# Two of 20 score blocks of a group by way of VectorE and GpSimd: a linear attention kernel on eight cores

## The chip, the cores and the metric
One Trainium2 chip, all 8 of its cores, each running the same program on a window of its own. The time is that of the slowest core, in device microseconds (us). No core talks to another.

## The reference, cut to what matters
The model is a chain of four stages: linear attention with a Taylor feature map, a gated recurrence, four mixing layers and a feed-forward net, with layer norms between. The change lies in the first, on input of 4 batches of 1024 tokens by 128 channels:

```python
def taylor_feature_map(x):                      # x: 16 features of one of 16 heads
    x2 = x[..., :, None] * x[..., None, :]
    return concatenate([ones, x / RRD, diag(x2) / (RD * R2), off(x2) / RD], axis=-1)
q, k = taylor_feature_map(q), taylor_feature_map(k)
kv = cumsum(k[..., None, :] * v[..., :, None], axis=2)
y = einsum('bhtD,bhtdD->bhtd', q, kv)
z = cumsum(k, axis=2)
y = y / (sum(q * z, axis=-1, keepdims=True) + EPS)
x = layernorm(x + y @ Wo.T)
```

The inner product of two such feature vectors is 1 + s + s*s/2 for s the scaled product of the plain features, which is ((1 + s)^2 + 1)/2. So the kernel makes scores 1 + s on TensorE, squares them, and adds the 1 elsewhere.

## The kernel before
**Groups.** Attention runs over 16 groups g: 4 batches b, and in each 4 groups of 4 heads (`gi` = 0 to 3). A group has 1024 keys in 8 tiles of 128, taken in the order `TILE_ORDER = (0, 7, 1, 6, 2, 5, 3, 4)` as steps i = 0 to 7, and 1024 queries in two halves a = 0, 1 of 512. Only queries at or behind a key tile count. That gives 20 blocks m (`BLOCKS`, L216): 0 to 3 for i = 0 (half 0: 0, 1; half 1: 2, 3), 4 for i = 1, 5 and 6 (half 0, 384 wide) and 7 and 8 for i = 2, 9 for i = 3, 10 (half 0, 256 wide, all four heads, 1024 elements) and 11, 12 for i = 4, 13 and 14 (384 wide) for i = 5, 15 (half 0, 128 wide, all four heads, 512 elements) and 16, 17 for i = 6, 18 and 19 for i = 7. A block of full width holds two heads, a narrow one four.

**A block's way.** `score` (TensorE, L394) multiplies into one of three PSUM slots. `square` (ScalarE, L494) reads the slot and writes the square to `probs`, a ring of four buffers, one for each step i. `mask` (VectorE, L601) treats the 12 blocks on the diagonal in place: it adds 1 to the 128 columns on the diagonal and multiplies them with `causal`, another tensor in SBUF, which zeroes what must not count. `add_step` (TensorE, L420) multiplies step (i, a) with the values and adds into the PSUM tile `sums`; `sums_out` (VectorE) takes the sums of a half to SBUF when all its steps are in.

**Waits.** Every engine runs its own list in a fixed order and waits on counting semaphores. A slot is free for its third next user when the square of its block is done (`slot_free`, L257). The users of slots are the blocks and the jobs of `jobs_after` (L243): the projection for the next batch ("parts", behind block 10 of each group of the first three batches), the output projection ("out", behind block 4) and a transpose ("turn", behind block 18), both only in the last group of a batch but the first: g = 7, 11, 15. After a projection ScalarE writes a high half, VectorE a low half (`low`), SyncE takes both to DRAM, and they come back as rows for later groups; a high half waits until the one that stood in its buffer has gone to DRAM.

**The order of VectorE and TensorE** is written out by hand in two functions called `group`. Beside masks VectorE has, in g = 7, 11, 15, the steps of a layer norm (`norm_step`: sum, statistics, moments, normalise) for the batch before; "normalise" waits for 1/deviation, which GpSimd makes as a power (`one_over_deviation`, L116). In the groups with gi = 1 and 2 of every batch but the first it has four divisions each (`divide`: a reciprocal and a product). GpSimd has nothing else to do in this stage than these three powers.

## Time and profile before

| | us |
|---|---|
| median of 3 runs | 624.96 (623.21 to 640.69) |
| the profiled execution, slowest core | 620.83 |
| its span, core 6 | 619.0 |
| spans of the eight cores | 611.2 to 619.0 |
| score groups in core 6, first score to last sums | 33.2 to 357 |
| TensorE, ScalarE, VectorE, GpSimd busy in the span | 534.5, 454.9, 389.9, 140.6 |

The profile is of one execution, on the core that was slowest. Times of instructions are counted from the start of the span. A core's granted clock of TensorE is given as a share of full speed, 1.00 or 0.50.

### The profile page before, as it was taken

Reading aid. Unit: us, or ns where it says so; the run is one execution under the profiler, and the core shown is the slowest. Engines: PE = TensorE matmul, PEld = TensorE weight load, DVE = VectorE, ACT = ScalarE, POOL = GpSimd, SP = SyncE. Lnnn points to the kernel's source line nnn. Section 1 sums busy time; section 2 is a strip of 40 time slices with the busy share of each in tenths; the row PEclk is TensorE's granted clock in tenths of the full one; section 3 lists DMA queues with packets and bytes.
Section 4 is the critical chain, followed back from the end, with each engine's and each line's share of the span. In section 5 each row is a group of like instructions: output and inputs, shape, how many; then the busy total and the mean of one; then the engine's idle time right before and its main releaser. Section 6 shows DMA issues by size and latency. Waiting matters only on the chain. (4 is left out here: it accounts for less than half of the span.)

```text
span 619.0 us, 10558 instructions; the slowest of 8 cores (611.2 to 619.0 us)
## 1 busy us (share of the span) xinstructions
PE 534.5 (86%) x3514; PEld 285.4 (46%) x3514; DVE 389.9 (63%) x985; ACT 454.9 (73%) x743; POOL 140.6 (23%) x175
## 2 busy tenths in 40 slices
PE   4687999999999999989999999984789988985866
PEld 2532333333343333333334345452478877874645
DVE  3413434436575447664665669954689999988565
ACT  2366999999988999989998832422388888885545
POOL 8000000000001000010000102911556656645334
PEclk9967999999999999999999999965699999998788
DMA  7999688878884889757782145000000000000000
GB/s 214 205 176 251 175 115 163 160 154 160 116 174 116 159 128 183 166 120 114 113 135 37 16 118 167 2 0 1 1 1 2 1 1 2 2 2 0 0 2 17
DMA packets 22263, 56.75 MB, mean 92 GB/s; under 512 B 6209, under 2 KB 8642, under 8 KB 21954
## 3 DMA queue, kind: packets, MB, share of 16 engines
q1 hardware_dynamic: 22178, 56.03, 45.6%
q8 instruction: 28, 0.46, 0.4%
q14 instruction: 25, 0.20, 0.1%
q10 hardware_dynamic: 32, 0.07, 0.1%
HBM read 34.84 MB, written 17.04 MB: 84 GB/s over the span
## 5 line engine op out<-in xcount | busy, mean ns | idle before, releaser
L497 ACT ACTIVATE att_probs<-att_slot 128x1024 f32<-128x1024 f32 (+2 forms) x320 | 276.1, 952 | 29.0 <-PE att_slot L405 27.7
L435 PE MATMUL att_sums<-att_probs,att_v_strips 128*32 128x512 f32 (+3 forms) x1536 | 162.4, 504 | 0.0
L405 PE MATMUL att_slot<-att_q_rows,att_k_rows 49*128 49x512 f32 (+3 forms) x768 | 134.4, 413 | 25.8 <-ACT att_probs L497 11.4
L405 PEld LDWEIGHTS att_slot<-att_q_rows,att_k_rows 49*128 49x128 f32 x768 | 64.8, 189 | 153.2 <-ACT att_probs L497 109.9
L605 DVE SCALAR_TENSOR_TENSOR att_probs<-att_probs,att_causal 128x256 f32<-128x256 f32 x192 | 96.0, 511 | 58.4 <-ACT att_probs L497 57.8
L120 POOL TENSOR_TENSOR rec_rstd<-rec_var_eps,rec_neg_half 128x8 f32<-128x8 f32 (+1 forms) x6 | 9.7, 1612 | 383.0 <-DVE rec_var_eps L113 383.0
L518 DVE SCALAR_TENSOR_TENSOR att_lo<-att_slot,att_hi 128x1024 fp32r<-128x1024 f32 x16 | 19.6, 1224 | 62.6 <-ACT att_hi L482 62.6
L435 PEld LDWEIGHTS att_sums<-att_probs,att_v_strips 128*32 128x32 f32 x1536 | 32.4, 109 | 54.9 <-issue 36.3
L579 DVE TENSOR_TENSOR y_strips<-att_sums,att_before 128x512 f32<-128x512 f32 x32 | 21.9, 688 | 37.1 <-PE att_sums L435 37.1
L1255 PE MATMUL mix_ring<-mix_c_xk,mix_from_ck 128*128 128x256 f32 x112 | 28.5, 398 | 6.6 <-DVE mix_c_xk L1564 6.6
L482 ACT ACTIVATE att_hi<-att_slot 128x1024 fp32r<-128x1024 f32 x16 | 16.4, 1025 | 22.2 <-PE att_slot L361 17.5
L1272 PE MATMUL mix_ring<-mix_from_cv,mix_relu 128*128 128x128 f32 x224 | 27.5, 276 | 2.4 <-ACT mix_relu L1415 2.3
L1272 PEld LDWEIGHTS mix_ring<-mix_from_cv,mix_relu 128*128 128x128 f32 x224 | 26.9, 192 | 3.9 <-ACT mix_relu L1415 3.3
L1255 PEld LDWEIGHTS mix_ring<-mix_c_xk,mix_from_ck 128*128 128x128 f32 x112 | 20.6, 194 | 11.7 <-DVE mix_c_xk L1564 9.4
L361 PE MATMUL att_slot<-den,att_wq 128*128 128x512 f32 x32 | 17.6, 676 | 7.0 <-DMA att_wk<-in_wkT 7.0
L833 ACT ACTIVATE rec_gate_forget<-rec_gate_ps_forget,rec_gate_bias 128x512 f32<-128x512 f32 x8 | 5.5, 688 | 24.4 <-PE rec_gate_ps_forget L782 24.4
L597 DVE RECIPROCAL att_weight<-den 128x128 f32<-128x128 f32 x24 | 22.7, 945 | 0.0
L1411 ACT ACTIVATE mix_relu<-mix_ring 128x256 f32<-128x256 f32 x56 | 19.7, 377 | 3.5 <-PE mix_ring L1255 3.5
L1415 ACT ACTIVATE mix_relu<-mix_relu 128x256 f32<-128x256 f32 x56 | 21.9, 420 | 0.4
L1530 DVE TENSOR_SCALAR mix_cm_xn<-stream,mix_cm_moments,mix_cm_rstd 128x128 f32<-128x128 f32 x30 | 18.5, 656 | 1.9 <-POOL mix_cm_rstd L1800 1.1
L1812 POOL TENSOR_TENSOR mix_e_old<-mix_top 128x256 f32<-128x256 f32 x16 | 11.1, 696 | 34.9 <-DVE mix_top L1586 34.9
L1218 PE MATMUL mix_ring<-mix_from_identity,mix_tm_xn 128*128 128x128 f32 x32 | 6.5, 286 | 12.4 <-DVE mix_tm_xn L1530 12.4
(228 smaller groups left out, 880.0 us busy)
## 6 DMA issues: line engine op xcount, KB each, us to landing
att_q_rows<-parts SPq DMA_DIRECT2D x96, 128.0 KB, 4.2
att_k_rows<-parts SPq DMA_DIRECT2D x96, 128.0 KB, 7.0
parts<-att_hi SPq DMA_DIRECT2D x16, 512.0 KB, 3.5
parts<-att_lo SPq DMA_DIRECT2D x16, 512.0 KB, 4.9
den<-in_xT SPq DMA_DIRECT2D x4, 512.0 KB, 8.0
rec_x_in_tok<-in_x SPq DMA_DIRECT2D x4, 512.0 KB, 6.3
num<-y_strips SPq DMA_DIRECT2D x63, 32.0 KB
den<-y_strips SPq DMA_DIRECT2D x63, 32.0 KB
```

The lines of the kernel that those rows point to most:

```text
L405: mm = nc.tensor.matmul(slot[:, to:to + queries.stop - queries.start], k_rows[gi % 2][rows, h, keys], q_rows[gi % 2][rows, h, queries], st ...
L435: mm = nc.tensor.matmul(sums[STRIP * h:STRIP * h + STRIP, from_:to], v_strips[:, j, HPG * gi + h, :], probs[i % RING][:, h, from_ - lo_:to ...
L497: nc.scalar.activation(probs_of(m), scores_of(g, m), ACT.Square).then_inc(squared, 1)
L518: nc.vector.scalar_tensor_tensor(lo[n % STAGES][:, :], source[:, :], 1.0 if n % 2 else SCALE, hi[n % STAGES][:, :].bitcast(F32), ALU.mult, ...
L579: nc.vector.tensor_tensor(y_strips[:, gi % 2, halves[a]].rearrange("p (n t) -> p n t", t=P), sums[:, halves[a]].rearrange("p (n t) -> p n ...
L597: nc.vector.reciprocal(weight[:, :], tile_n(den)).then_inc(weight_done, 1)
L605: nc.vector.scalar_tensor_tensor(diag, diag, 1.0, causal[:, None, :].to_broadcast([P, n_heads_of(m), P]), ALU.add, ALU.mult).then_inc(prob ...
L1255: nc.tensor.matmul(bank_of(r, "c_keys", f), w_ck[:, of_layer(r, FFN, f)], of(c_xk, r), start=True, stop=True).then_inc(kk_ready[f], 1)
L1272: mm = nc.tensor.matmul(bank_of(r, "c_values")[:, cols(t)], of(relu[f], r)[:, cols(t)], w_cv[:, of_layer(r, FC * C, f)], start=(f == 0), s ...
L1411: nc.scalar.activation(of(relu[f], r), bank_of(r, "c_keys", f), ACT.Relu).then_inc(relu_done[f], 1)
L1415: nc.scalar.activation(of(relu[f], r), of(relu[f], r), ACT.Square).then_inc(squared[f], 1)
L1530: ins = nc.vector.tensor_scalar(norm["xn"][r % HELD][:, t, :], token_tile(buf, r, t), norm["moments"][r % HELD][:, t, 0:1], norm["rstd"][r ...
```

## The change
Blocks 10 and 15 are no longer squared by ScalarE. VectorE copies their scores from the slot to `probs`, and GpSimd squares them there, in place. The slot is free once the copy is done; the mask waits for GpSimd. The order of TensorE's and VectorE's list is another one, the projection job stands behind block 7 and not 10, the output projection behind block 1 and not 4, and GpSimd's power for a norm stands in its list between the squares of blocks 10 and 15 of g = 7, 11, 15.

```diff
-        scores_ready, squared, probs_ready = (sem(n) for n in ("scores_ready", "squared", "probs_ready"))
+        scores_ready, squared, copied, pool_squared, probs_ready = (sem(n) for n in ("scores_ready", "squared", "copied", "pool_squared", "probs_ready"))
+        SHARED = (10, 15)
+        squared_to = lambda g, m: (N_BLOCKS - len(SHARED)) * g + sum(n not in SHARED for n in range(m + 1))
+        pool_squared_to = lambda g, m: len(SHARED) * g + sum(n in SHARED for n in range(m + 1))
-        PARTS_AT, OUT_AT, TURN_AT = 10, 4, 18
+        PARTS_AT, OUT_AT, TURN_AT = 7, 1, 18
...
+                if m in SHARED:
+                    pe.wait_ge(copied, pool_squared_to(at_g, m))
+                else:
+                    pe.wait_ge(squared, squared_to(at_g, m))
...
@@ TensorE: the whole of its order
                 at(g, score, 0)
+                at(g - 1, add_step, 5, 1)
                 at(g, score, 1)
+                at(g, score, 2)
+                at(g, score, 3)
                 at(g - 1, add_step, 6, 1)
-                at(g, score, 2)
-                at(g - 1, add_step, 7, 1)
-                at(g, score, 3)
                 at(g - 1, add_step, 6, 0)
                 at(g, score, 4)
                 at(g, score, 5)
+                at(g - 1, add_step, 7, 1)
                 at(g, score, 6)
                 at(g, score, 7)
-                at(g, add_step, 0, 0)
                 at(g, score, 8)
                 at(g, score, 9)
                 at(g, add_step, 0, 1)
+                at(g, add_step, 0, 0)
                 at(g, score, 10)
+                at(g, score, 11)
+                at(g, score, 12)
                 at(g, add_step, 1, 1)
-                at(g, score, 11)
-                at(g, add_step, 2, 0)
-                at(g, score, 12)
                 at(g, add_step, 2, 1)
                 at(g, score, 13)
                 at(g, score, 14)
+                at(g, add_step, 2, 0)
                 at(g, score, 15)
                 at(g, score, 16)
                 at(g, add_step, 3, 1)
                 at(g, score, 17)
-                at(g, add_step, 4, 1)
+                at(g, add_step, 4, 0)
                 at(g, score, 18)
                 at(g, score, 19)
-                at(g, add_step, 4, 0)
-                at(g, add_step, 5, 1)
+                at(g, add_step, 4, 1)
...
@@ ScalarE
                 for m in range(N_BLOCKS):
-                    square(g, m)
+                    if m not in SHARED:
+                        square(g, m)
...
@@ VectorE
+            def copy_scores(g, m):
+                dve.wait_ge(scores_ready, N_BLOCKS * g + m + 1)
+                buffer_free(dve, g, BLOCKS[m][0])
+                nc.vector.tensor_copy(probs_of(m), scores_of(g, m)).then_inc(copied, 1)
...
@@ VectorE: the whole of its order as it is now, without the lines taken out
+                at(g, norm_step, "sum")
+                at(g - 1, mask, 19)
+                at(g, mask, 0)
+                at(g, norm_step, "statistics")
+                at(g, mask, 1)
+                at(g, norm_step, "moments")
+                at(g, divide, 0)
+                at(g - 1, sums_out, 1)
+                at(g - 1, sums_out, 0)
+                at(g, divide, 1)
+                at(g, mask, 4)
+                at(g, split_low)
+                at(g, mask, 5)
+                at(g, mask, 6)
+                at(g, copy_scores, 10)
+                at(g, mask, 9)
+                at(g, norm_step, "normalise")
+                at(g, mask, 10)
+                at(g, copy_scores, 15)
+                at(g, mask, 13)
+                at(g, divide, 2)
+                at(g, mask, 14)
+                at(g, mask, 15)
+                at(g, divide, 3)
+                at(g, mask, 18)
+                at(g - 1, next_values)
...
@@ GpSimd
-            for b in range(NB - 1):
-                one_over_deviation(nc, pool, rec, b, slice(0, NT))
+            for g in range(N_GROUPS):
+                b, gi = divmod(g, GROUPS)
+                for n, m in enumerate(SHARED):
+                    if n == len(SHARED) - 1 and b >= 1 and gi == NORM_GROUP:
+                        one_over_deviation(nc, pool, rec, b - 1, slice(0, NT))
+                    pool.wait_ge(copied, pool_squared_to(g, m))
+                    nc.gpsimd.tensor_tensor(probs_of(m), probs_of(m), probs_of(m), ALU.mult).then_inc(pool_squared, 1)
```

## Rows read from the trace of the kernel before
**Rows 1.** Busy time by stretch: us, TensorE, its weight loads, VectorE, ScalarE, GpSimd, clock
```profile
52.70:59.50 6.80, 6.48 (x38) 1.88 (x37) 1.92 (x5) 4.72 (x7) 0.00 (x0) 0.50 0.99 288
...
175.90:199.20 23.30, 21.58 (x178) 9.37 (x174) 14.23 (x45) 19.20 (x23) 1.97 (x1) 1.00 0.60 126
199.20:219.10 19.90, 18.75 (x152) 6.65 (x148) 8.10 (x15) 18.38 (x22) 0.00 (x0) 1.00 0.76 147
98.80:118.10 19.30, 18.52 (x154) 6.62 (x150) 8.54 (x17) 18.15 (x22) 0.00 (x0) 1.00 0.88 151
316.30:333.70 17.40, 16.68 (x150) 5.91 (x146) 11.67 (x23) 17.03 (x21) 0.00 (x0) 1.00 0.75 105
```
**Rows 2.** TensorE in order of time: start, us, instruction, [idle before, releaser]
```profile
109.41 0.43 PE L435 MATMUL att_sums<-att_probs,att_v_strips 128*32 128x128 f32 x8
109.77 0.50 PE L405 MATMUL att_slot<-att_q_rows,att_k_rows 49*128 49x512 f32 x2
...
110.98 0.50 PE L405 MATMUL att_slot<-att_q_rows,att_k_rows 49*128 49x512 f32 x2
111.41 1.06 PE L435 MATMUL att_sums<-att_probs,att_v_strips 128*32 128x512 f32 x8
112.41 0.79 PE L405 MATMUL att_slot<-att_q_rows,att_k_rows 49*128 49x384 f32 x8
113.76 0.50 PE L405 MATMUL att_slot<-att_q_rows,att_k_rows 49*128 49x512 f32 x2 [0.56 <-ACT att_probs L497]
...
116.85 1.28 PE L435 MATMUL att_sums<-att_probs,att_v_strips 128*32 128x256 f32 x16
118.06 0.74 PE L405 MATMUL att_slot<-att_q_rows,att_k_rows 49*128 49x512 f32 x4
118.73 1.06 PE L435 MATMUL att_sums<-att_probs,att_v_strips 128*32 128x512 f32 x8
...
122.75 0.99 PE L405 MATMUL att_slot<-att_q_rows,att_k_rows 49*128 49x384 f32 x4 [0.17 <-ACT att_probs L497]
...
126.76 1.98 PE L361 MATMUL att_slot<-den,att_wq 128*128 128x512 f32 x4
128.68 0.43 PE L435 MATMUL att_sums<-att_probs,att_v_strips 128*32 128x128 f32 x8
```
**Rows 3.** The page's costliest groups: busy us, mean ns, idle before and its releaser
```profile
L497 ACT ACTIVATE att_probs<-att_slot 128x1024 f32<-128x1024 f32 (+2 forms) x320 | 276.1, 952 | 29.0 <-PE att_slot L405 27.7
```
**Rows 4.** Groups by line and form, VectorE: busy us, mean ns, idle before
```profile
L605 DVE SCALAR_TENSOR_TENSOR att_probs<-att_probs,att_causal 128x512 f32<-128x512 f32 x64 | 43.0, 688 | 6.7 <-ACT att_probs L497 6.2
...
L518 DVE SCALAR_TENSOR_TENSOR att_lo<-att_slot,att_hi 128x1024 fp32r<-128x1024 f32 x16 | 19.6, 1224 | 62.6 <-ACT att_hi L482 62.6
```
**Rows 5.** The same view for GpSimd
```profile
L1834 POOL TENSOR_TENSOR mix_lead_v<-mix_lead,mix_v 128x256 f32<-128x256 f32 x15 | 10.9, 730 | 0.0
...
L966 POOL TENSOR_TENSOR mix_from_ck<-mix_from_ck,mix_from_vectors 128x2048 f32<-128x2048 f32 x1 | 4.6, 4587 | 0.0
```
**Rows 6.** VectorE and GpSimd in order of time, after attention
```profile
382.82 0.69 DVE L880 TENSOR_TENSOR rec_added<-rec_gate_input,rec_gate_cell 128x512 f32<-128x512 f32 x1
...
387.40 2.82 POOL L966 TENSOR_TENSOR mix_from_k<-mix_from_k,mix_from_shares 128x512 f32<-128x512 f32 x1
...
389.28 1.48 DVE L880 TENSOR_TENSOR rec_added<-rec_gate_input,rec_gate_cell 128x512 f32<-128x512 f32 x1
```
**Rows 7.** The norm in group 7, in order of time
```profile
192.25 1.97 POOL L120 TENSOR_TENSOR rec_rstd<-rec_var_eps,rec_neg_half 128x8 f32<-128x8 f32 x1 [177.88 <-DVE rec_var_eps L113]
...
194.26 2.14 DVE L126 TENSOR_SCALAR den<-den,rec_moments,rec_rstd 128x128 f32<-128x128 f32 x8 [0.55 <-POOL rec_rstd L120]
```
**Rows 8.** Group 0, in order of time
```profile
49.48 1.02 ACT L482 ACTIVATE att_hi<-att_slot 128x1024 fp32r<-128x1024 f32 x1 [4.70 <-DMA parts<-att_lo]
...
51.81 1.03 PE L405 MATMUL att_slot<-att_q_rows,att_k_rows 49*128 49x384 f32 x8 [3.19 <-DVE att_lo L518]
...
60.25 0.73 PE L405 MATMUL att_slot<-att_q_rows,att_k_rows 49*128 49x512 f32 x4
```

More of the change, by code:

```diff
@@ L219, in attention @@
         n_heads_of = lambda m: HPG if BLOCKS[m][2] == ALL else HPG // 2
-        squared_to = lambda g, m: N_BLOCKS * g + m + 1
+        SHARED = (10, 15)
+        squared_to = lambda g, m: (N_BLOCKS - len(SHARED)) * g + sum(n not in SHARED for n in range(m + 1))
+        pool_squared_to = lambda g, m: len(SHARED) * g + sum(n in SHARED for n in range(m + 1))
         MASKED = [m for m, (i, a, _) in enumerate(BLOCKS) if a == tile(i) * P // BANK]
@@ L255, in attention, with wait_squared @@
         slot_of = lambda *user: slots[place_of[user] % len(slots)]
+        def wait_squared(engine, g, m):
+            if m in SHARED:
+                engine.wait_ge(pool_squared, pool_squared_to(g, m))
+            else:
+                engine.wait_ge(squared, squared_to(g, m))
         def slot_free(pe, *user):
@@ L263, in slot_free @@
             if kind == "block":
-                pe.wait_ge(squared, squared_to(*divmod(which, N_BLOCKS)))
+                at_g, m = divmod(which, N_BLOCKS)
+                if m in SHARED:
+                    pe.wait_ge(copied, pool_squared_to(at_g, m))
+                else:
+                    pe.wait_ge(squared, squared_to(at_g, m))
             elif kind == "parts":
@@ L431, in add_step @@
                 else:
-                    pe.wait_ge(squared, squared_to(g, last))
+                    for m in range(last + 1):
+                        if BLOCKS[m][0:2] == (i, a) and (m == last or (m in SHARED) != (last in SHARED)):
+                            wait_squared(pe, g, m)
                 from_, to = from_of(i, a), halves[a].stop
@@ L599, in divide @@
                 nc.vector.tensor_tensor(tile_n(num), tile_n(num), weight[:, :], ALU.mult).then_inc(weight_done, 1)
+            def copy_scores(g, m):
+                dve.wait_ge(scores_ready, N_BLOCKS * g + m + 1)
+                buffer_free(dve, g, BLOCKS[m][0])
+                nc.vector.tensor_copy(probs_of(m), scores_of(g, m)).then_inc(copied, 1)
             def mask(g, m):
-                dve.wait_ge(squared, squared_to(g, m))
+                wait_squared(dve, g, m)
                 diag = probs_of(m)[:, :, 0:P]
@@ L628, in group @@
             def group(g):
+                at(g, norm_step, "sum")
                 at(g - 1, mask, 19)
+                at(g, mask, 0)
[3 more added lines that the diff above has]
+                at(g, divide, 0)
                 at(g - 1, sums_out, 1)
-                at(g, mask, 0)
                 at(g - 1, sums_out, 0)
-                at(g, mask, 1)
+                at(g, divide, 1)
                 at(g, mask, 4)
-                at(g, norm_step, "sum")
+                at(g, split_low)
                 at(g, mask, 5)
-                at(g, divide, 0)
                 at(g, mask, 6)
-                at(g, norm_step, "statistics")
-                at(g, split_low)
-                at(g, divide, 1)
-                at(g, norm_step, "moments")
+                at(g, copy_scores, 10)
                 at(g, mask, 9)
+                at(g, norm_step, "normalise")
                 at(g, mask, 10)
+                at(g, copy_scores, 15)
                 at(g, mask, 13)
-                at(g, norm_step, "normalise")
                 at(g, divide, 2)
                 at(g, mask, 14)
+                at(g, mask, 15)
                 at(g, divide, 3)
-                at(g, mask, 15)
                 at(g, mask, 18)
```

## The prediction
> **What bounds the kernel now.** I read the page first, then the busy time by stretch, then TensorE's instructions of one group in order of time. Of the span of 619.0 us, the sixteen score groups take the stretch from 33.2 us to about 357 us, and only there does the change touch anything. In an ordinary group (score 0 to score 0, 98.8 to 118.1) TensorE has 18.52 us of records in 19.30 and ScalarE 18.15 [rows 1]: the busy shares do not say which of the two is the bound. The order of time does. The group repeats every 19.27 us (109.41 to 128.68), and most steps of TensorE start as soon as the step before lets them: an add step of 128 columns is followed after 0.36 us, one of 512 after 1.00, so 256 and 384 columns stand at 0.57 and 0.79; a score of two heads takes 0.43 ahead of an add step, 0.33 ahead of another score (0.67 for two), and the projection for the next batch 1.92 [rows 2]. Only in two places is TensorE really held by ScalarE. Scores 13, 14 and 15 (112.41) take 1.35 us where such short scores need about 0.7, and scores 5 and 6 are held up about 0.4 in all, of which the row at 122.75 shows the second part. So about 1.0 us of 19.27 is waiting and 18.25 is TensorE's own. That is the limit of what relief of ScalarE can give here, whatever is taken off it.
>
> **What is taken off ScalarE.** Two of 20 squares, of 1024 and 512 elements: at a mean of 952 ns [rows 3] some 1.6 us a group. ScalarE falls to about 16.5 and is no bound any more. At that price the gain is not 1.6 us but at most the 1.0 us of waiting.
>
> **TensorE's order.** The twelve add steps stood in eleven places between scores and stand now in nine. Two add steps in a row cost 1.21 us where they cost 0.57 + 0.79 apart, and the score ahead of a place costs 0.10 more than elsewhere [rows 2]; two places fewer save 0.2 to 0.4. I take 18.0 us for TensorE alone.
>
> **The new chain.** Block 10 goes VectorE, GpSimd, VectorE, and block 15's copy stands on VectorE behind mask 10. I count from the start of score 10. Its matmuls end at 0.5 [rows 2]; the copy from PSUM isn't in the trace, nearest is the split of 1024 elements from the same slot, 1.22 us [rows 4]: copied at 1.8. Mask 9 follows, 0.69 us for 512 elements, 0.6 in a row of them: 2.4. GpSimd's square of 1024: a product of 256 took 0.73 mean, one of 2048 took 4.59 [rows 5]; a line through them gives 2.4 (1.3 for 512), half the long one 2.3, four short ones 2.9. I take 2.4, the line's value.
>
> Do the mask and the square run side by side? A VectorE product of 512 elements took 0.69 at 382.82; the same at 389.28 took 1.48, and ended 0.5 us after the GpSimd product that ran over it had ended (387.40 + 2.82) [rows 6]. So one waits for the other where both read two tensors, and mask 9 and square 10 go one after the other: squared at 4.9, masked at 5.6, block 15 copied at 6.3. Without the hold-off it would be 5.6. The Trainium skill has this as a rule, in "SBUF — State Buffer", section "SBUF: two separate sides": an instruction of VectorE with two SBUF inputs and one of GpSimd that reads SBUF shut each other out for a whole instruction. The trace agrees (0.69 against 1.48), and by the rule the sum is the one below, without it about 7.5 us less.
>
> When does TensorE come to score 18, which needs the slot of block 15? Scores 10 to 12 take 1.1, the add steps (1,1) and (2,1) 1.25, scores 13 and 14 0.55, (2,0) 0.8, scores 15 and 16 0.65, (3,1) 0.57, score 17 0.43, (4,0) 0.57: 5.9 us. Step (4,0) itself wants mask 10 at 5.35. So TensorE waits about 0.45 in each group, and a group takes 18.45: **0.8 us less** than 19.27. Bounds: 0 of waiting if the hold-off is absent, 1.0 with a square of 2.9. Queued behind copy 15 on VectorE are masks 13 and 14; GpSimd's second square shuts mask 14 out until about 7.9, so it is done 2.0 us after score 18; add step (5,1), now behind the next group's score 0, asks for it at 2.2. That is covered by 0.2 us, and if the cover goes it costs what it lacks.
>
> Nine ordinary groups with a projection (1 to 6, 8 to 10): -7.2. The groups of the last batch have none and take 17.4 [rows 1]. TensorE needs 1.9 less there, so 16.1 + 0.45, some waiting for ScalarE in addition: about 16.85, three times -0.5: -1.6.
>
> **The three groups that normalise (7, 11, 15).** Here the order of GpSimd's queue counts. The power for 1/deviation stands behind square 10, the normalising stands on VectorE ahead of mask 10 and waits for that power. Before, GpSimd was idle and VectorE took the normalising late: 1.97 us and 2.14 us [rows 7]. Now both lie inside the chain: mask 10 is done at 5.6 + 4.1 = 9.7, block 15 copied at 10.4, and TensorE, at step (4,0) by 5.35, idles for 4.4 us with only the one step before its next wait. The output projection moves up from behind score 4 to behind score 1. It needs all divisions of the group before, and the last of these (two reciprocals wait behind the late masks) is done about 4.1 us after score 18, where TensorE comes at 3.4: 0.75 more. Such a group and what the transpose leaves in the next took 23.3 + 19.9 - 19.3 = 23.9 [rows 1]. Now: 18.45 + 4.1 + 0.75 + 3.0 of output projection and transpose, as before, + 0.3 = 26.6. **+2.7 each, +8.1.**
>
> **The clock.** In group 0 TensorE sat idle 3.19 us ahead of 51.81 [rows 8], and the stretch 52.7 to 59.5 then ran at a granted clock of 0.50 [rows 1], that is at 1.2 GHz and not 2.4. The same steps, score 13 of one group to score 0 of the next, took 8.44 us there (51.81 to 60.25) and 5.65 in an ordinary group (112.41 to 118.06) [rows 2, 8]: a fall costs 2.8 us. A pause of 4.4 us in each of the three groups is longer than the one that was followed by a fall, so I count three: **+8.4** (bounds 0 and 10).
>
> **Group 0.** The projection of the next batch moves from behind block 10 to behind block 7. Its high half waits on ScalarE for a DMA that lands at 49.48 [rows 8], which doesn't land earlier for that. Behind it now lie squares 8 and 9 too, and on TensorE scores 10 to 12 and the steps (1,1), (2,1), (2,0): 1.1 + 1.25 + 0.8 = 3.15 us that ran before the wait. With the chain's 0.45: **+3.6**. In cores whose DMA lands in time it is less (bound 0). The later DMAs have a whole group as cover; the tail has one more pair of add steps, +0.3.
>
> **Sum.** -7.2 - 1.6 + 8.1 + 8.4 + 3.6 + 0.3 = +11.6, about +12 us on the profiled execution's 620.8 (span 619.0 and 1.8 around it): 632.5. The median shown is 624.96, 4.1 above this execution; on it the forecast is 637.
>
> **Rivals.**
> *The square is slow* (2.9 us, or its queue adds as much): 0.5 more in 12 groups and as much in the three others, and mask 14 comes late for (5,1) by a like amount: +7 to +12, 644 to 649. For it: four short products give 2.9. Against: the long one gives 2.3. 18%.
> *The clock holds* in the three groups: -8.4, 628. For it: only one pause of this kind lies in the score stage; against: it was the shorter. 16%.
> *No hold-off, masks under the square*: -0.7 in the three groups, -0.45 in twelve: -7.5, 629.5. The masks next to the power weren't lengthened, but that reads 8 elements. 10%.
> *TensorE isn't the bound* (the other side): if the 18.25 us were paced by ScalarE through the three slots, the relief would be the whole 1.6 us in twelve groups, -9.6, and the pause in the normalising groups would be caught up in part, since TensorE would have reserve (-5): 622, not slower. It decides from 1.3 us of gain a group on. Against: steps keep 1.00 and 0.43 where nobody is waited for. 8%.
> *As forecast*, 630 to 643: 48%.
>
> **How the numbers follow.** About 2% is what a measurement of this kernel can tell from no change, 12.5 us. The forecast lies at that edge: since what is thinly covered (mask 14, the late divisions) can only add, I give 28 of its 48% to slower, and all 18 of the slow square: slower 0.46. Within 2%: the other 20, the clock's 16, the hold-off's 10 and half of the last rival, 0.50. Faster by over 2% needs 612 and less, thus the last rival together with a clock that holds and no hold-off: the other half of it, 0.04. The range of 8 in 10 goes from 626 (clock holding, or relief in full less a part) to 648 (slow square): 626 to 648.
>
> **What would show it.** Right: ordinary groups of 18.2 to 18.7 us; VectorE's mask 9 or GpSimd's square lengthened by the other; in groups 7, 11 and 15 a pause of TensorE of over 4 us ahead of step (4,0), the power directly behind a square, and a granted clock of 0.5 behind it; group 0 longer by 3 us on the cores whose high half waits for DMA. Wrong: ordinary groups under 17.8 (ScalarE was the bound) or over 19 (the chain is longer), or three pauses without a fall of the clock.

## The result, and the profile after

| | before | after |
|---|---|---|
| median of 4 runs each, side by side, us | 624.09 (622.07 to 640.69) | 616.87 (616.14 to 617.53) |
| the profiled execution, slowest core | 620.83 | 617.22 |
| its span | 619.0 | 615.3, core 4 |
| mean span of the eight cores | 615.2 | 610.7 |

The ratio is 0.9895, interval 0.9862 to 0.9927: a little faster (the run of 640.69 was in a slower state that some executions of any version fall into, and is left out of the ratio), where 637 us and a range of 626 to 648 had been forecast. Sign and range were both missed.

Busy time by stretch of the changed kernel, core 4 (columns as in [rows 1]; the stretches are group 7, the fall of the clock in it, an ordinary group, a group of the last batch):
```profile
169.00:194.90 25.90, 22.37 (x176) 10.13 (x172) 17.68 (x50) 18.13 (x21) 5.38 (x3) 0.93 0.53 117
190.90:194.30 3.40, 3.40 (x16) 2.05 (x18) 1.46 (x4) 1.64 (x2) 1.12 (x1) 0.50 0.00 0
197.90:215.50 17.60, 17.53 (x152) 6.56 (x148) 10.80 (x19) 16.71 (x20) 3.42 (x2) 1.00 0.77 155
307.60:323.70 16.10, 15.84 (x148) 5.83 (x144) 12.93 (x25) 15.63 (x19) 3.42 (x2) 1.00 0.86 127
```
Against [rows 1], an ordinary group went from 19.27 to 17.63 us (score 0 to score 0, in all cores), one of the last batch from 17.35 to 16.17, and group 7 from 23.3 to 25.9 in this core (25.9 to 27.1 over the eight). TensorE has records in 17.53 of 17.60 us: it waits for nothing. TensorE of an ordinary group, in order of time, with the idle time ahead of a row in brackets, if it has any:
```profile
108.76 1.00 PE L417 MATMUL att_slot<-att_q_rows,att_k_rows 49*128 49x256 f32 x8
109.70 1.28 PE L449 MATMUL att_sums<-att_probs,att_v_strips 128*32 128x128 f32 x16
110.91 0.62 PE L417 MATMUL att_slot<-att_q_rows,att_k_rows 49*128 49x384 f32 x4
...
113.45 0.50 PE L417 MATMUL att_slot<-att_q_rows,att_k_rows 49*128 49x512 f32 x2
113.89 0.64 PE L449 MATMUL att_sums<-att_probs,att_v_strips 128*32 128x256 f32 x8
114.45 0.73 PE L417 MATMUL att_slot<-att_q_rows,att_k_rows 49*128 49x512 f32 x4
```
No row from score 10 (108.76) to score 18 (114.45) has a bracket; in [rows 2] the row behind scores 13 to 15 had [0.56 <-ACT att_probs L497]. VectorE and GpSimd in the same time, which together are the new chain:
```profile
109.31 1.23 DVE L619 COPY att_probs<-att_slot 128x1024 f32<-128x1024 f32 x1
110.45 0.68 DVE L625 SCALAR_TENSOR_TENSOR att_probs<-att_probs,att_causal 128x512 f32<-128x512 f32 x1
112.92 0.69 DVE L625 SCALAR_TENSOR_TENSOR att_probs<-att_probs,att_causal 128x512 f32<-128x512 f32 x1 [1.79 <-POOL att_probs L700]
113.53 0.68 DVE L619 COPY att_probs<-att_slot 128x512 f32<-128x512 f32 x1
...
110.61 2.27 POOL L700 TENSOR_TENSOR att_probs<-att_probs 128x1024 f32<-128x1024 f32 x1 [12.80 <-DVE att_probs L619]
114.29 1.15 POOL L700 TENSOR_TENSOR att_probs<-att_probs 128x512 f32<-128x512 f32 x1 [1.41 <-DVE att_probs L619]
```
Counted from score 10, as the prediction counts: copied at 1.78, mask 9 done at 2.37, squared at 4.12, mask 10 done at 4.85, block 15 copied at 5.45. TensorE comes to step (4,0) at 5.13 and to score 18 at 5.69, 0.28 and 0.24 us behind what they wait for.

In group 7 it is the other way round. GpSimd, VectorE and TensorE of core 4:
```profile
183.18 2.27 POOL L700 TENSOR_TENSOR att_probs<-att_probs 128x1024 f32<-128x1024 f32 x1 [14.83 <-DVE att_probs L619]
185.42 1.67 POOL L120 TENSOR_TENSOR rec_rstd<-rec_var_eps,rec_neg_half 128x8 f32<-128x8 f32 x1
...
187.12 2.14 DVE L126 TENSOR_SCALAR den<-den,rec_moments,rec_rstd 128x128 f32<-128x128 f32 x8 [3.42 <-POOL rec_rstd L120]
189.18 0.68 DVE L625 SCALAR_TENSOR_TENSOR att_probs<-att_probs,att_causal 128x512 f32<-128x512 f32 x1
...
189.91 0.64 PE L449 MATMUL att_sums<-att_probs,att_v_strips 128*32 128x256 f32 x8 [3.39 <-DVE att_probs L625]
190.51 0.51 PE L417 MATMUL att_slot<-att_q_rows,att_k_rows 49*128 49x512 f32 x2
190.95 1.97 PE L133 MATMUL att_slot<-rec_identity,den 128*128 128x128 f32 x8
```
Square, power, normalising and mask 10 stand in line, TensorE pauses 3.39 us ahead of step (4,0), and the clock falls to 0.50 at 190.9. Each core has one such fall in each of the groups 7, 11 and 15 (3.4 or 6.8 us long, 16.6 us over the three in the mean); the kernel before has none there.

Where the time went, mean over the eight cores, us:

| part of the span | forecast | measured |
|---|---|---|
| groups 1 to 6, 9, 10 | -6.4 | -13.1 |
| groups 13, 14 | -1.0 | -2.4 |
| groups 7, 11, 15 and 8, 12 behind them | +15.2 | +5.8 |
| group 0, and the start ahead of it | +3.6 | +2.4 and +1.1 |
| from the last score on | +0.3 | +1.6 |
| sum | +11.7 | -4.6 (the mean span: -4.5) |

(The forecast's terms are put together anew: eight and two of its twelve ordinary gains of -0.8 and -0.5, the three norm groups at +2.7 and the falls at +2.8 with the two groups behind them.) Two rows carry the miss: ordinary groups gained twice what was forecast, and the norm groups lost little more than a third of it. The table is of one execution of each kernel, 3.6 us apart on their slowest cores, where the ratio stands for about 6.5 us.

### The profile page after: what moved, and what is told of

Read it like the earlier page. It is cut to its first block and busy times, and to the rows that moved or that the text cites. A ratio compares the mean times of both kernels' runs of the same rounds, so it can differ in the third digit from the quotient of the medians.

```text
span 615.3 us, 10590 instructions; the slowest of 8 cores (602.4 to 615.3 us)
## 1 busy us (share of the span) xinstructions
PE 525.1 (85%) x3514; PEld 288.0 (47%) x3514; DVE 419.9 (68%) x1017; ACT 433.0 (70%) x711; POOL 195.6 (32%) x207
## 5 line engine op out<-in xcount | busy, mean ns | idle before, releaser
L511 ACT ACTIVATE att_probs<-att_slot 128x1024 f32<-128x1024 f32 (+2 forms) x288 | 254.0, 962 | 38.8 <-PE att_slot L417 37.1
L449 PE MATMUL att_sums<-att_probs,att_v_strips 128*32 128x512 f32 (+3 forms) x1536 | 156.2, 503 | 10.2 <-DVE att_probs L625 10.1
L700 POOL TENSOR_TENSOR att_probs<-att_probs 128x1024 f32<-128x1024 f32 (+1 forms) x32 | 55.7, 1741 | 270.6 <-DVE att_probs L619 270.6
L417 PE MATMUL att_slot<-att_q_rows,att_k_rows 49*128 49x512 f32 (+3 forms) x768 | 122.8, 406 | 17.6 <-DMA att_k_rows<-parts 8.2
L625 DVE SCALAR_TENSOR_TENSOR att_probs<-att_probs,att_causal 128x256 f32<-128x256 f32 x192 | 98.4, 539 | 55.9 <-ACT att_probs L511 29.2
L417 PEld LDWEIGHTS att_slot<-att_q_rows,att_k_rows 49*128 49x128 f32 x768 | 61.4, 189 | 128.0 <-ACT att_probs L511 65.7
L449 PEld LDWEIGHTS att_sums<-att_probs,att_v_strips 128*32 128x32 f32 x1536 | 35.2, 109 | 66.2 <-issue 38.9
L594 DVE TENSOR_TENSOR y_strips<-att_sums,att_before 128x512 f32<-128x512 f32 x32 | 20.6, 686 | 19.4 <-PE att_sums L449 19.4
L619 DVE COPY att_probs<-att_slot 128x1024 f32<-128x1024 f32 (+1 forms) x32 | 30.6, 955 | 3.7 <-PE att_slot L417 3.6
L373 PE MATMUL att_slot<-den,att_wq 128*128 128x512 f32 x32 | 18.8, 719 | 10.6 <-DMA att_wk<-in_wkT 10.3
```

Source lines behind the costliest of these rows:

```text
L417: mm = nc.tensor.matmul(slot[:, to:to + queries.stop - queries.start], k_rows[gi % 2][rows, h, keys], q_rows[gi % 2][rows, h, queries], st ...
L449: mm = nc.tensor.matmul(sums[STRIP * h:STRIP * h + STRIP, from_:to], v_strips[:, j, HPG * gi + h, :], probs[i % RING][:, h, from_ - lo_:to ...
L511: nc.scalar.activation(probs_of(m), scores_of(g, m), ACT.Square).then_inc(squared, 1)
L594: nc.vector.tensor_tensor(y_strips[:, gi % 2, halves[a]].rearrange("p (n t) -> p n t", t=P), sums[:, halves[a]].rearrange("p (n t) -> p n ...
L619: nc.vector.tensor_copy(probs_of(m), scores_of(g, m)).then_inc(copied, 1)
L625: nc.vector.scalar_tensor_tensor(diag, diag, 1.0, causal[:, None, :].to_broadcast([P, n_heads_of(m), P]), ALU.add, ALU.mult).then_inc(prob ...
```

## The experiments

After the result the theory, A in what follows, was the prediction's picture with other sizes: TensorE bounds the ordinary groups with its own list and with waits for ScalarE's load, the new list is shorter than thought, the chain of copy, square and mask fits under it, and the loss sits in the norm groups, in that chain and the clock. Its rivals stand in each expectation. The time of a group below is from score 0 to score 0, the same in all cores within 0.03 us unless said.

**1. The order alone.** All 20 squares on ScalarE, the changed orders and places of jobs kept.
```diff
-        SHARED = (10, 15)
+        SHARED = ()
...
-                at(g, copy_scores, 10)
...
-                at(g, copy_scores, 15)
```
GpSimd then has only the three powers, and makes each as soon as it can.

> The changed kernel's orders of TensorE and VectorE and its places for the jobs, but ScalarE squares all 20 blocks; no copies, no squares on GpSimd. Theory A (the new list of TensorE is what made the ordinary group short, 17.63 us, and ScalarE's relief only made room for it): the group falls below 19.27 here too, to the 18.1 us that ScalarE then needs (its 16.72 us plus 1.4 for two squares in a row), 18.1 to 18.4; the last batch's groups 16.6 to 17.3; groups 7, 11 and 15 without the chain. Theory B (the relief made it, the order is neutral): 19.2 us. Whole kernel: A about 612 to 616, B about 630.

Measured: 609.0 us, ratio 0.976 (0.9746 to 0.9775). Ordinary groups 18.30, last batch 16.87, groups 7 and 11 21.15, group 15 18.49 to its last score (before 19.4, after 23.3), no fall of the clock in them. An ordinary group by stretch, and ScalarE in it:
```profile
100.30:118.60 18.30, 18.05 (x152) 6.62 (x148) 8.55 (x16) 17.74 (x22) 0.00 (x0) 1.00 0.92 159
```
```profile
99.42 8.50 ACT L511 ACTIVATE att_probs<-att_slot 128x1024 f32<-128x1024 f32 x10
108.38 1.03 ACT L496 ACTIVATE att_hi<-att_slot 128x1024 fp32r<-128x1024 f32 x1 [0.45 <-PE att_slot L373]
109.30 10.46 ACT L511 ACTIVATE att_probs<-att_slot 128x1024 f32<-128x1024 f32 x12
```
With the new order ScalarE runs through with one pause of 0.45 us: here, and only here, it is the bound. The order brings 0.97 of the 1.64 us, and the whole kernel is 8 us faster than the changed one, and 3 us faster than theory A gave.

**2. The sharing alone.** Orders and job places of the kernel before; blocks 10 and 15 by VectorE and GpSimd.
```diff
+        SHARED = (10, 15)
...
                 at(g, mask, 6)
                 at(g, norm_step, "statistics")
+                at(g, copy_scores, 10)
                 at(g, split_low)
...
                 at(g, mask, 10)
+                at(g, copy_scores, 15)
```


> Blocks 10 and 15 by way of VectorE and GpSimd, but the orders and job places of the kernel before; VectorE's copy 10 stands ahead of the low half, copy 15 behind mask 10. Theory A: the old list of TensorE needs 18.25 us without waiting, so the ordinary group takes 18.2 to 18.5 and not 17.6. Theory B: 17.6 to 17.7. Groups 7, 11, 15: the normalising stands behind mask 13 and lengthens no chain to TensorE but the power waits behind square 10: 22 to 23.5 us, no fall of the clock. Group 0 as before. Whole kernel: A 607 to 611, B 598 to 602.

Measured: 626.78 us, ratio 1.0051 (1.0034 to 1.0068). Ordinary groups 19.27, exactly as before; groups 7 and 11 24.0, group 15 20.64. A miss: theory A had the waits gone. By stretch, and what TensorE waits for, in order of time:
```profile
97.30:116.60 19.30, 18.52 (x154) 6.63 (x150) 10.85 (x19) 16.83 (x20) 3.05 (x2) 1.00 0.84 151
```
```profile
101.99 0.99 PE L417 MATMUL att_slot<-att_q_rows,att_k_rows 49*128 49x384 f32 x4 [0.17 <-ACT att_probs L511]
...
112.26 0.50 PE L417 MATMUL att_slot<-att_q_rows,att_k_rows 49*128 49x512 f32 x2 [0.56 <-ACT att_probs L511]
```
ScalarE has 16.83 instead of 18.15 us of work and the same two waits stand there as in [rows 2]. The 0.56 is score 16 waiting for the slot of block 13, whose square can't begin until score 13 is made: a round trip through one slot, in which blocks 10 and 15 have no part. ScalarE in the kernel before shows it too: ahead of the square of block 13 it stands idle itself, and waits for TensorE's score.
```profile
112.89 8.57 ACT L497 ACTIVATE att_probs<-att_slot 128x768 f32<-128x768 f32 x10 [0.35 <-PE att_slot L405]
```
This wait "for ScalarE" was not a wait for its load.

**3. TensorE's turns, in the kernel before.** Theory T: TensorE's own time depends on how often it turns between scores and add steps. The rival is that the group is paced by slots and ScalarE.
```diff
                 at(g, score, 1)
-                at(g - 1, add_step, 6, 1)
                 at(g, score, 2)
+                at(g - 1, add_step, 6, 1)
                 at(g - 1, add_step, 7, 1)
...
                 at(g, score, 11)
-                at(g, add_step, 2, 0)
                 at(g, score, 12)
+                at(g, add_step, 2, 0)
                 at(g, add_step, 2, 1)
```


> The kernel before with two runs of scores joined: score 2 stands ahead of the add steps (6,1) and (7,1) of the group before, which now follow each other, and score 12 stands ahead of (2,0) and (2,1). Same jobs, same waits to ask for, no VectorE copies, no GpSimd squares; TensorE turns two times less between scores and add steps. Theory T (TensorE's own time is set by how often it turns: a third score in a row costs 0.24 us against 0.43 ahead of an add step, two add steps of 512 in a row 0.89 + 0.99 against 0.99 + 0.99): 0.19 us less at the first place and about 0.2 at the second, the waits at scores 5, 6 and 16 go along with their own score, so a group takes 18.85 to 18.95 instead of 19.27, 13 such groups -4.5 us, median about 620, ratio 0.993. Rival (the group is paced by ScalarE and the three slots, and the order matters only through those waits): 19.2 to 19.3, no change, ratio 1.000.

Measured: 617.65 us, ratio 0.9912 (0.9879 to 0.9945). Ordinary groups 18.79, last batch 16.96: 0.48 less, somewhat more than expected. TensorE in order of time:
```profile
109.40 0.43 PE L435 MATMUL att_sums<-att_probs,att_v_strips 128*32 128x128 f32 x8
109.76 0.73 PE L405 MATMUL att_slot<-att_q_rows,att_k_rows 49*128 49x512 f32 x4
110.42 1.71 PE L435 MATMUL att_sums<-att_probs,att_v_strips 128*32 128x384 f32 x16
112.06 0.80 PE L405 MATMUL att_slot<-att_q_rows,att_k_rows 49*128 49x384 f32 x8
113.41 0.50 PE L405 MATMUL att_slot<-att_q_rows,att_k_rows 49*128 49x512 f32 x2 [0.55 <-ACT att_probs L497]
```
Score 11 to score 13 takes 2.30 us (109.76 to 112.06), where [rows 2] has 2.64 (109.77 to 112.41) for the same two scores and the same two add steps; the wait at score 16 is the same 0.55. Two exchanges in TensorE's list thus give 5.6 us, about as much as the whole change (ratio 0.9895), and leave the waits as they were.

The Trainium skill says in "TensorEngine Tiling (Array Packing)", section "Key Properties", that a change of the tiling mode drains TensorE. Scores use two row tiles of the array, add steps four column tiles of 32. The trace agrees in kind: one place less gave 0.14 us at scores 0 to 3 and 0.34 at scores 11 to 13. That the drain is what these times are made of is not shown.

**4. One step moved, turns unchanged.** In the kernel before, step (2,1) stands behind score 15 instead of behind score 12.
```diff
                 at(g, score, 12)
-                at(g, add_step, 2, 1)
                 at(g, score, 13)
                 at(g, score, 14)
                 at(g, score, 15)
+                at(g, add_step, 2, 1)
                 at(g, score, 16)
```


> The kernel before with a single edit in TensorE's list: add step (2,1) stands behind scores 13, 14 and 15 and not ahead of them. Theory L (the wait of 0.6 us ahead of score 16 is the way of one slot, score 13 to its square to score 16, with ScalarE itself idle just before; it is filled by work put between, and not by less work for ScalarE): the ordinary group falls from 19.27 to about 18.8 us, the kernel by 6 to 7 us, 617. Theory S (ScalarE's load sets the 19.27): no change, 624.

Measured: 629.91 us, ratio 1.01 (1.0067 to 1.0134); ordinary groups 19.48, last batch 17.77. A miss for both theories, which had 18.8 us and no change. The wait at score 16 is gone, but TensorE now stands at scores 13 and 15:
```profile
106.73 1.19 PE L405 MATMUL att_slot<-att_q_rows,att_k_rows 49*128 49x384 f32 x8 [0.37 <-DVE att_lo L518]
```
Score 13 takes the slot of the projection, which VectorE frees only after ScalarE's high half. The add step had covered that. The number of turns is the same; every add step and every score outside this place takes what it took before, and the waits went from 1.0 to about 1.2 us.

**5. How much the chain has in reserve.** A GpSimd write of a buffer that nobody reads, between the signal for the copy and the square of block 10, in the changed kernel.
```diff
+        spare = sb("spare", [P, 704])        # second run: 2200
...
                     pool.wait_ge(copied, pool_squared_to(g, m))
+                    if n == 0:
+                        nc.gpsimd.memset(spare[:, :], 0.0)
                     nc.gpsimd.tensor_tensor(probs_of(m), probs_of(m), probs_of(m), ALU.mult).then_inc(pool_squared, 1)
```


> The changed kernel with a memset of 704 elements on GpSimd between its wait for copy 10 and square 10, some 0.7 us, so that the square ends when the prediction had it end (about 4.9 us after the start of score 10, and not 4.15). If the size of the square was what the prediction had wrong in the chain, TensorE now waits ahead of add step (4,0) and score 18 by about 0.4 us: ordinary groups of 18.0 to 18.1 us, and the kernel about 6 us slower than the changed one (623). Rival: the list has reserve, the groups stay at 17.63 (617).

> The changed kernel with a GpSimd memset of 2200 elements (a buffer that nobody reads; 704 took 0.69 us, so about 2.1) between the signal for the copy and the square of block 10. It ran 0.69 us for 704 while mask 9 held the square up anyway, which then ended only 0.26 later than without, and the group grew by 0.07, so 0.2 us of reserve were left. Theory A (the chain copy, square, mask 10, copy 15 ends 0.2 us ahead of score 18 and is the next limit): the square ends about 1.7 us later than in the changed kernel, of which 1.5 show: ordinary groups 19.0 to 19.3, last batch 17.6 to 17.9, median 640 or more. Rival (other waits give way, TensorE finds slots elsewhere): under 18.3.

Measured: with 704 elements 621.26 us, ratio 0.9959 (0.9931 to 0.9986), ordinary groups 17.70; with 2200, 648.4 us, ratio 1.0387 (1.0335 to 1.0438), ordinary groups 18.94 where the clock holds. The second, core 0 (in this kernel L450 is the add step, L703 the square, L626 the mask, L702 the added write):
```profile
114.67 1.93 POOL L702 MEMSET att_spare<- 128x2200 f32 x1 [12.60 <-DVE att_probs L620]
116.56 1.90 POOL L703 TENSOR_TENSOR att_probs<-att_probs 128x1024 f32<-128x1024 f32 x1
```
```profile
119.23 0.64 PE L450 MATMUL att_sums<-att_probs,att_v_strips 128*32 128x256 f32 x8 [1.20 <-DVE att_probs L626]
```
The square ended 1.50 us later, counted from score 10 (5.62 instead of 4.12), and the group grew by 1.31: 0.19 of reserve, as the first run had it (0.26 later, 0.07 longer; that run missed its expectation because the added write ran while mask 9 held the square up anyway; the rest of its 4 us over the changed kernel lies in group 0, in the norm groups and at the end). So the chain that the prediction describes exists, and each us by which it exceeds its reserve costs an us. In the changed kernel it doesn't exceed it.

The same run tells two things more. The square takes 1.90 us when no mask runs beside it, against 2.27 in the changed kernel. And in core 3 the same pause of 1.20 us was followed by a fall of the clock in six of the ordinary groups, each of which then took 20.46 us:
```profile
142.60:146.00 3.40, 3.40 (x20) 0.71 (x15) 3.15 (x6) 1.74 (x2) 1.15 (x1) 0.50 0.08 20
```
In core 0 the same pauses had a fall only in one of the ordinary groups. A fall of 3.4 us thus cost 1.52 us.

**6. Mask 9 ahead of the copy**, in the changed kernel.
```diff
-                at(g, copy_scores, 10)
                 at(g, mask, 9)
+                at(g, copy_scores, 10)
```


> The changed kernel with VectorE's mask 9 ahead of copy 10, so that no mask runs beside square 10. The square shows 2.27 us there with a mask of 0.68 us over its first 0.52. Theory H (the two shut each other out; what the record shows is 0.52 of waiting and 1.75 of work): square 10 shows 1.75 us in the ordinary groups. Rival: 2.27 us, the mask cost it nothing. The group keeps 17.6 us if copy 10 isn't late for score 13, at most 0.3 more.

Measured, in one run: 620.2 us, groups of 17.86, and the square by itself:
```profile
105.78 1.89 POOL L700 TENSOR_TENSOR att_probs<-att_probs 128x1024 f32<-128x1024 f32 x1 [13.39 <-DVE att_probs L619]
```
1.89 and not 2.27: the mask had stretched it by 0.38, less than the 0.52 expected, since 1.75 had been expected of the square alone. The 0.23 us of the group don't come from the chain, which ends at 5.60. Score 13 waits, since the slot of block 10 is freed by the copy, which now is done 0.5 us later.

**7. The power first**, in the changed kernel: GpSimd makes 1/deviation ahead of square 10; then, in a second run, the normalising stands behind copy 15 and mask 13 as well.
```diff
-                    if n == len(SHARED) - 1 and b >= 1 and gi == NORM_GROUP:
+                    if n == 0 and b >= 1 and gi == NORM_GROUP:
                         one_over_deviation(nc, pool, rec, b - 1, slice(0, NT))
```


> The changed kernel with one edit: GpSimd makes the power of groups 7, 11 and 15 ahead of square 10 and not behind it. Theory C (the pause of 3.4 to 3.9 us in these groups is the power of 1.67 and the normalising of 2.14 us in the chain, and the clock falls because of it): with the power gone from the chain the normalising runs beside square 10, mask 10 is at most 0.5 us later than in an ordinary group, no pause over 1 us, the clock stays at 1.00; groups 7 and 11 take about 22.5 us instead of 26 to 27, the kernel about 10 us less, 605 to 608. Rival D (the normalising and the square shut each other out): 24 us for these groups, 609 to 612.

> As the one with the power first, and the normalising moved behind copy 15 and mask 13. Theory C: mask 10 and copy 15 are on time as in an ordinary group, but the transpose behind score 18 now waits for the normalising, done about 2 us after TensorE gets there: groups 7 and 11 about 23.5 to 24, so 1 us each worse than with the power alone first. Rival: TensorE has enough other work and nothing is lost, 22 us.

Measured: 611.82 us, ratio 0.9791 (0.977 to 0.9813), and 613.32, ratio 0.9848 (0.9808 to 0.9889). In the first, groups 7 and 11 take 22.45 in core 6, where the clock holds, and 23.8 to 24.8 where it falls (25.8 to 27.1 in the changed kernel); ordinary groups stay at 17.63. The power goes off the path, but the normalising now meets the square, as rival D had it:
```profile
179.79 3.71 DVE L126 TENSOR_SCALAR den<-den,rec_moments,rec_rstd 128x128 f32<-128x128 f32 x8
...
179.36 2.27 POOL L700 TENSOR_TENSOR att_probs<-att_probs 128x1024 f32<-128x1024 f32 x1 [3.90 <-DVE att_probs L619]
```
```profile
184.16 0.74 PE L449 MATMUL att_sums<-att_probs,att_v_strips 128*32 128x256 f32 x8 [1.46 <-DVE att_probs L625]
```
The normalising takes 3.71 instead of 2.14 us, and a pause of 1.46 is left, after which the clock fell in this core and held in core 6, with the same pause. The Trainium skill's rule in "SBUF — State Buffer", section "SBUF: two separate sides", is that VectorE in a two-port mode, or with two SBUF inputs, and GpSimd shut each other out for a whole instruction; this row agrees, with 1.57 us, all of it in the first of its eight instructions, which ends when the square has ended (181.7 and 181.63). In the second run group 11 takes 23.4 us in the six cores where its clock holds: 1 us more than in the first, as expected.

**8. No sharing in the norm groups.** In groups 7, 11 and 15 all squares are ScalarE's and the power runs early; in group 0 the projection stands behind block 10.
```diff
+        norm_group = lambda g: g >= GROUPS and g % GROUPS == GROUPS - 1
+        is_shared = lambda g, m: m in SHARED and not norm_group(g)
...
+        parts_at = lambda g: 10 if g == 0 else PARTS_AT
...
+                if norm_group(g):
+                    one_over_deviation(nc, pool, rec, b - 1, slice(0, NT))
+                    continue
```


> The changed kernel, but in groups 7, 11 and 15 ScalarE squares all 20 blocks (no copies, no squares on GpSimd, the power as early as it can be), and in group 0 the projection stands behind block 10 again (the low half behind mask 9). Ordinary groups 17.63, last batch 16.17, groups 7 and 11 as with the order alone, 20.5 to 21.2, no fall of the clock there; group 0 about 2 to 3 us shorter where its high half waits for DMA. Against the order alone: 12 groups of 0.67 us less, 8 us, and group 0: 599 to 602. Rival: what a shorter group gives is taken by the DMA of the rows, 604 to 607.

Measured: 602.87 us, ratio 0.9669 (0.9639 to 0.9699). Ordinary groups 17.63, groups 7 and 11 21.33, group 15 18.68, no falls in them; the norm groups and the whole are just over what was expected. Group 7:
```profile
160.20:181.50 21.30, 21.14 (x174) 9.40 (x174) 15.82 (x47) 18.84 (x23) 1.67 (x1) 1.00 0.69 137
```
TensorE has records in 21.14 of 21.30 us. The norm groups with those behind them are 8.6 us shorter than before, where the change made them 5.8 longer: sharing two blocks there, with the power behind the square and the falls of the clock that followed, cost 14 us.

**9. Group 0 alone**, in the changed kernel: the projection behind block 10 and its low half behind mask 9, in group 0 only.

> The changed kernel with one thing undone in group 0 alone: the projection of the next batch stands behind block 10 again and its low half behind mask 9. If the early place costs what was forecast (the high half waits on ScalarE for a DMA, and what ran before that wait now stands behind it): score 0 of group 1 comes 2 to 3.5 us earlier on the cores whose DMA is late, median 614 to 615, ratio to before about 0.985. Rival (group 0 is set by when its input arrives, and what stands ahead is then made up or not needed): within 1 us of the changed kernel, 616 to 617.5, and group 0 as long as in the changed kernel.

Measured: 618.41 us, ratio 0.9931 (0.99 to 0.9962), not to be told from the changed kernel. The rows of group 0 in the changed kernel, core 4, are the high half and scores 10 to 13:
```profile
51.95 1.02 ACT L496 ACTIVATE att_hi<-att_slot 128x1024 fp32r<-128x1024 f32 x1 [9.38 <-DMA parts<-att_lo]
...
54.28 1.65 PE L417 MATMUL att_slot<-att_q_rows,att_k_rows 49*128 49x256 f32 x8 [7.24 <-DVE att_lo L533]
...
57.99 0.62 PE L417 MATMUL att_slot<-att_q_rows,att_k_rows 49*128 49x384 f32 x4
```
In this experiment the high half starts 12.7 to 17.6 us behind score 0, on the later cores when its DMA has landed. Score 13 follows it by 2.3 us, as it does in the kernel before on the cores that wait for the DMA, and by 6 us in the changed one (57.99 - 51.95). Where the high half starts by 14.2, on four cores, group 0 takes 20.3 to 21.7 us; in the changed kernel it takes 24.2 and 25.9 at a start of 12.9 and 13.5, so about 4 us are saved there. On the other four cores it takes 25 to 29, no less than in the changed kernel at the same start (26.5 at 14.9 us, 28.0 at 16.5; there 26.9 at 15.0, 28.1 at 16.8). TensorE's pause is shorter there as well (3.13 us at 16.5, against 7.24 at 16.8), but the clock stays down for 10.2 to 17.1 us instead of 6.8. What is saved behind the wait is given back by the clock, and the slowest core, which sets the time, is one of these. How this DMA's landing comes to differ by 5 us between cores and runs stays open.

**10. One turn less again**, on the version of experiment 8: score 0 of the next group ahead of (4,1) and (5,1).
```diff
-                at(g, score, 0)
-                at(g - 1, add_step, 5, 1)
...
                 at(g, score, 19)
+                at(g + 1, score, 0)
                 at(g, add_step, 4, 1)
+                at(g, add_step, 5, 1)
```


> The version without sharing in the three normalising groups (602.9 us), with one more turn of TensorE taken out of every group: score 0 of the next group stands behind score 19 ahead of the add steps (4,1) and (5,1), which follow each other. Theory T: a third score in a row 0.24, two add steps in a row 1.7 instead of 0.43 + 1.0 + 0.78 apart: 0.15 to 0.2 us less per group, ordinary groups 17.45 to 17.5, 15 groups -2.5 us, median about 600.5, if mask 14 (done 1.3 us after score 18) is in time for (5,1), which asks for it at 1.9. Rival: the mask or square 17 is late, 17.6 or more.

Measured: 600.79 us, ratio 0.9639 (0.9608 to 0.9671). Ordinary groups 17.52, last batch 16.05. The two runs' intervals overlap, but the groups are 0.11 shorter in every core. It is the fastest version of this study.
```profile
106.30:123.80 17.50, 17.43 (x150) 6.59 (x148) 10.81 (x19) 16.62 (x20) 3.41 (x3) 1.00 0.91 162
```

## Why the prediction was wrong

**What bounds the kernel: right.** TensorE's order of time was the right view, and the rival "TensorE isn't the bound" fell with experiment 2: 1.3 us off ScalarE gave nothing. (With the new list and all squares on ScalarE it is the bound, in experiment 1; the changed kernel isn't that one.)

**TensorE's new order: mis-sized.** "Two places fewer save 0.2 to 0.4; I take 18.0 us" failed. TensorE without a wait takes 17.63, so the order saves 0.6 of 18.25. The prices were on the rows, but they were applied to two places only. Added up step by step, the new list has three pairs of add steps in a row where the old had one (each about 0.13 less; (1,1) and (2,1) take 1.21 us from 109.70 to 110.91, and 0.36 + 1.00 apart), which is 0.26, and its scores cost 0.36 less in all, nearly all of it at scores 10 to 12, which take 0.94 in a row (108.76 to 109.70) and took 0.43 each where they stood apart. Experiments 3 and 10 show the size of such a place: 0.11 to 0.34 us. Of the 0.82 us that an ordinary group came out under its 18.45, 0.37 is this term; the other 0.45 is the wait of the chain, below.

**"The limit of what relief of ScalarE can give": wrong in cause, right as a bound.** The 1.0 us of waiting did go, but not through relief, which by itself removed none of it (experiment 2). The new list alone puts other work into the round trips; ScalarE's load then is the next limit (18.30, experiment 1), and only there is the sharing worth something, 0.67 us.

**The chain: right in kind, mis-sized by 0.85 us.** Forecast 6.3 us to the end of copy 15, measured 5.45. Of the 0.85, 0.75 lie between the end of mask 9 and that of the square (4.9 - 2.4 forecast, 4.12 - 2.37 measured): the square needs 1.90 by itself and not 2.4, and 0.15 of that did not wait for mask 9's end. The line through two products with other operands was the wrong reading; both its ends (2.3 and 2.9) lay too high. The hold-off itself is there. TensorE came at 5.69 (forecast 5.9), so 0.24 us of reserve stood where a wait of 0.45 had been forecast. Experiment 5 with 2200 elements shows that a chain 1.50 longer costs 1.31; the forecast's own 6.3 would have cost 0.6 to 0.7.

**The norm groups: right in place, too large.** Power directly behind the square, pause ahead of step (4,0), mask 10 late and three falls of the clock came as described. The pause was 3.4 instead of 4.4 (the shorter square again; power and normalising took 1.67 and 2.14 instead of 4.1 together). The output projection, put at 0.75 of waiting, waited about 0.2. The falls were counted at 8.4 for the three. Nine of the 24 in the eight cores lasted 3.4 us and fifteen 6.8; at experiment 5's price, 1.52 for a short one, and 1.05 more for a long one (group 7: 25.9 against 26.95 us), they cost about 6.5 a core. The miss of 9.4 us is thus, estimated, 3.8 from the five groups' own lower time (three times 0.82, twice 0.68), 2.1 from the chain (4.1 us put on top of an ordinary group, 3.4 of pause measured, in three groups), 1.6 from the output projection and 1.9 from the clock. Without sharing, these groups gain (experiment 8).

**Group 0: the step was right, the +3.5 for +3.6 in part luck.** Of it, 1.1 us is a later start that has nothing to do with the term. The step, 3 us of work put behind a wait, is seen: score 13 comes 6 instead of 2.3 us behind the high half. Its worth depends on when the high half can start, so that group 0 takes 20.8 to 28.2 us over the cores of the kernel before and 18.9 to 28.5 in the changed one, and a mean of one execution says little. In the mean of the cores it is 26.1 to 28.2 us in the seven kernels of this study with the projection behind block 7, and 22.5 to 26.7 in the seven with it behind block 10. Undoing the step gives about 4 us back on cores where the high half starts by 14.2 us and nothing on the later ones, where the forecast had seen the full term (experiment 9).

**The rest.** From the last score on, 1.6 us more for +0.3. All of it lies between the last score and the last add step, 5.3 us instead of 3.6, with a granted clock of 0.73 to 0.83 in the mean of that stretch where it was 1.00 before; with no sharing and no fall in group 15 (experiment 8) it is 4.1. So 1.2 of the 1.6 belong to the norm group too. The error of the sum is 6.7 + 1.4 + 9.4 us less in the three group rows, 1.3 more here.

**Chances.** The outcome, ordinary groups under 17.8, had been written down as a sign that ScalarE had been the bound. Experiment 2 shows that it had not been; it becomes the bound only with the new list (experiment 1). The sign read a mechanism out of a number that a mere mis-sizing could also give. All rivals but that of another bound shared the 18.0 us, and none had a reason for 617; one that put the list's own time at its lower bound was missing.

## What to carry to other kernels

Before an engine is relieved, ask of each wait for it whether it is a wait for its load or a round trip through one buffer: here 1.3 us less load gave nothing in the old order and 0.67 in the new one. On TensorE, join steps of the same tiling; add up a new list step by step, with the price of each neighbourhood, before anything else. And where an occasional stage (here the norm, in 3 of 16 groups) uses the helper engine too, leave the sharing out of it: here that was worth 14 us.

## What was not expected of the hardware

- GpSimd's product of a tensor with itself in place takes 1.90 us for 1024 elements and 1.15 for 512, less than products with two different tensors had led to expect (2.3 to 2.9).
- A pause of TensorE as short as 1.20 or 1.46 us was followed by a fall of the clock in some groups and cores and not in others, with the same list of TensorE ahead of it (experiments 5 and 7). What decides between them is not shown.
- The price of a turn between scores and add steps differs from place to place, 0.14 and 0.34 us in one list.
